# Another interleaving of two units in flight in a software-pipelined kernel

## The chip, the cores and the metric

The kernel runs on the 8 cores of one Trainium2 chip. Each core computes two of the 16 sequences on its own, with all weights; the cores exchange nothing. The time is the device time of the slowest core, in microseconds. Engines are called PE (TensorE), DVE (VectorE), ACT (ScalarE), POOL (GpSimd) and SP (SyncE, which issues the DMAs).

## The reference

Input x is 16 x 256 x 128, single precision. Two branches start from its layer norm and are added to it:

```python
xn = _layernorm(x, axis=-1)
x = x + _L0_attn_ref(xn, ...) + _L0_ffn_ref(xn, ...)

# _L0_attn_ref, the mixer: q, k, v = silu(causal_dwconv(xn @ W)), beta = sigmoid(xn @ Wb)
o_delta, _ = delta_rule(qh, kh, vh, beta, lam)   # a scan over 8 chunks of 32 tokens
short, long = fir_conv(v, fir_short_w), fir_conv(v, fir_long_w)   # 3 and 63 taps
p = fusion_gate(xn, short, long, delta, v, ...)  # mean, variance, max, norm of each stream, two-layer gate, softmax
o = p[..., 0:1] * short + p[..., 1:2] * long + p[..., 2:3] * delta + p[..., 3:4] * v
o = rms_norm(o, norm_w) @ Wo

# _L0_ffn_ref, the transformer: 6 layers, 16 heads of 64, windows of 32 tokens
for i in range(6):
    x = attn_layer(shift_tokens(x), ...) + x     # q, k normed and rotated, local softmax attention
    x = ffn_layer(shift_tokens(x), ...) + x      # norm, a * gelu(gate), second product
```

## The kernel before

A front part (`delta_mixer`) computes the norm, the mixer's projections, the inverse of its chunks and six of the eight bands of the long filter. Then `local_transformer` runs 12 **units**: unit u is sequence u % 2 in layer u // 2. Each engine has a hand-written list of calls, `body(x, y)`, which `pipeline` repeats 13 times: pass k issues calls for unit x = k (its projections, rotations, norms and scores) mixed with calls for unit y = k - 1 (its softmax, weighted values, output product and feed-forward). An engine takes its list strictly in order; every call waits on semaphores for what it needs from other engines, and returns at once where its unit does not exist. So the order of calls in the five lists is the schedule.

A unit goes like this. ACT and DVE split the input in a high and a low half (`high_half`, `low_half`). PE makes eight projections of 512 columns (`query_key` 0 to 7) and four of `value`. DVE rotates each of the eight (`rotate`, two multiplications), ACT squares it, DVE sums the squares; POOL adds the two rotated halves (`add`), and once the root is polished (`polish` 0 to 2, for chunks 0 to 3, 4 to 5, 6 to 7) it scales them (`scale`). PE turns each chunk (`turn_qk`), ACT and DVE copy it out (`turned_out`, `keys_out`). Then four steps of attention, each: `score` on PE, `top` (maximum) on DVE, `lower` on PE (subtracts it), `exp` on ACT, `total` on DVE, `norm` on POOL, `turn_probs` on PE, `probs_out` on ACT, `weigh` on PE, `heads_taken`, `turn_heads`, `heads_out`. Then `join_heads`, the norm (`attended`, `centre`, `mean`, `variance`, `floor_variance`, `polish_norm`, `spread`, `deviate`, `affine`), and the feed-forward (`ffn_in`, `gelu`, `hidden`, `ffn_out`, `layer_out`).

The second unit of each layer (1, 3, 5, 7, 9) also converts the six pieces of the next layer's weights (`next_weights`, on ACT for the high and on DVE for the low half; pieces 4 and 5 in the next pass) and scales the rotation tables (`next_rotation` on POOL). SP writes the values to memory and reads them back as windows after the value copies (`window`), and loads the next layer's weights (`next_wqkv`; in the first pass between the two windows).

The mixer's rest is spread over units by constants: the scan (`scan_read`, `scan_u`, `scan_write`, `scan_step`, eight each, `product_uw`, `product_kq`, `upper_diagonal`, `turn_w`) and the two last bands (`long_band` 6 and 7, `band_out`) in unit 0; the statistics of the four streams (`short_tap`, `sum_stream`, `centre_stream`, `square_stream`, `variance_stream`, `top_stream`, `stats_out`) in unit 1; the gate (`gate_mid`, `gate_logit`) as y in passes 2 and 3; its softmax (`gate_logits`, `exp_gate`, `gate_probs`), `mix`, `sum_mix` and `norm_mix` in unit 4, "the unit that mixes"; `turn_mix` and `project_mix` in pass 5.

The loop and two of the waits that matter:

```python
def pipeline(body):
    for k in range(UNITS_ALL + 1):
        body(Item(k), Item(k - 1))
...
need(act, S["layer_out"], (x.u - (NSEQ - 1)) * 2)      # high_half
need(dve, S["xs_hi_ready"], x.u + 1)                   # low_half
need(pe, S["maxed"], x.u * 4 + (k + 1))                # lower
```

Of the kernel before, what the change touches and what calls it, by code (L numbers as in the profile page):

```python
# [681 lines left out]
def local_transformer(nc, state, ident, f, tail, m, a, v_d, base, out_d):  # L682
# [3 lines left out]
    with ExitStack() as stack:  # L686
# [170 lines left out]
        def _(pool):  # L857
# [71 lines left out]
            def body(x, y):  # L929
                norm(y, 1)  # L930
                norm(y, 2)
                add(x, 0)
                centre_stream(x, 0)
                norm(y, 3)
                add(x, 1)
                add(x, 2)
                mix(x, 0)
                mix(x, 1)
# [3 lines left out]
                mix(x, 2)  # L942
                mix(x, 3)
                scale(x, 0)
                scale(x, 1)
                sum_mix(x)
                centre_stream(x, 3)
                add(x, 4)
                scale(x, 2)
                add(x, 5)  # L950
                scale(x, 3)
                scale(x, 4)
                next_rotation(x)
# [4 lines left out]
                scale(x, 7)  # L958
                norm(x, 0)
# [5 lines left out]
        def _(act):  # L965
# [222 lines left out]
            def body(x, y):  # L1188
                keys_out(y, 7, 1)
                probs_out(y, 0)  # L1190
                high_half(x)
                u_out(x, 0)
                u_out(x, 1)
                exp(y, 2)
                heads_taken(y, 0)
                probs_out(y, 1)
                exp(y, 3)
                heads_out(y, 0)
                square(x, 0)
                exp_gate(x)  # L1200
                heads_taken(y, 1)
                probs_out(y, 2)
                square(x, 1)
                next_weights(y, 5)
# [5 lines left out]
                square_stream(x, 0)  # L1210
                square(x, 3)
                band_out(x, 6)
                band_out(x, 7)
                heads_taken(y, 3)
                value_out(x, 0)
                value_out(x, 1)
                heads_out(y, 3)
                roots(x, 0)
                square(x, 4)
                next_weights(x, 0)  # L1220
                square_stream(x, 1)
# [5 lines left out]
                square_stream(x, 2)  # L1227
# [3 lines left out]
                square(x, 6)  # L1231
                norm_root(y)
                roots(x, 1)
                turned_out(x, 2)
                square_stream(x, 3)
# [3 lines left out]
                keys_out(x, 3, 1)  # L1239
                affine(y)  # L1240
# [7 lines left out]
                gelu(y, 2)  # L1248
                keys_out(x, 5, 0)
                keys_out(x, 5, 1)  # L1250
                next_weights(x, 3)
                mid_gelu(y, 1)
                exp_table(y)
                logits_out(y)
                exp(x, 0)
                turned_out(x, 6)
                next_weights(x, 4)
                exp(x, 1)
                keys_out(x, 7, 0)

# [985 lines left out]
```

## Time and profile before

| | us |
|---|---|
| median of 3 runs | 577.18 |
| lowest and highest run | 577.1, 581.47 |
| the profiled execution | 580.32 |
| its span, slowest core (core 1) | 578.5 |
| its span, fastest core (core 0) | 568.2 |

The profile is one execution, read on its slowest core. Times in rows are microseconds from the start of the span. Busy time of PE includes modelled ends of pipelined matmuls. "[0.92 <-DVE xs_lo L1281]" behind an instruction says that the engine stood idle for 0.92 us before it, and that a write of xs_lo by DVE at line 1281 released it; "issue" means that nothing the profile shows was waited for. L1729 is a projection, L1770 turn_qk, L1794 and L1799 a score, L1978 a long band, L1990 a scan read, L2008 and L2012 a scan write, L1295 the first half of a rotation, L1322 the first operation of a polish, L157 a conversion of weights, L1571 to L1593 the gate's softmax, L915 a mix.

### The profile page before, as it was taken

The numbers are of one execution on the slowest core, as the hardware profiler recorded it, in microseconds if no ns is written. First come the engines' busy times: TensorE is split into PE (matmuls) and PEld (weight loads), VectorE is DVE, ScalarE is ACT, GpSimd is POOL, SyncE is SP. The second block draws the span as 40 slices with busy tenths as digits, with TensorE's granted clock in tenths as the row PEclk, the third lists the DMA queues.
The fourth block names the chain that finished last, engine by engine and source line by source line (L and its number), as shares of the span: only waits on it lengthen the run. The fifth ranks groups of instructions, "written<-read, shape, count | busy, mean of one in ns | idle before, by whom it ended". The sixth has DMA issues, their size and how long they took to land.

```text
span 578.5 us, 16709 instructions; the slowest of 8 cores (568.2 to 578.5 us)
## 1 busy us (share of the span) xinstructions
PE 511.2 (88%) x6522; PEld 395.7 (68%) x6522; DVE 431.7 (75%) x959; ACT 384.3 (66%) x766; POOL 315.2 (54%) x297
## 2 busy tenths in 40 slices
PE   1976886897899999979999999999999999999965
PEld 1775654576686777666787777777778677777743
DVE  3495673898786877979879878799867998677612
ACT  2454152577778779648678776797677976877633
POOL 5162254385465666586556665675655757556400
PEclk9965886997999999989999999999999999999997
DMA  6952046222336434156334275331771422624300
GB/s 126 281 153 79 5 93 191 49 70 70 73 120 188 102 101 115 17 136 192 79 100 111 73 199 137 99 83 32 210 198 53 105 56 73 166 60 128 85 1 9
DMA packets 25373, 61.00 MB, mean 105 GB/s; under 512 B 3920, under 2 KB 7248, under 8 KB 24528
## 3 DMA queue, kind: packets, MB, share of 16 engines
q1 hardware_dynamic: 25296, 59.95, 38.7%
q8 instruction: 52, 0.85, 0.6%
q14 instruction: 25, 0.20, 0.1%
HBM read 47.09 MB, written 12.85 MB: 104 GB/s over the span
## 4 chain that ended last, share of the span: by engine, by line
PE 49%; POOL 20%; issue 14%; DVE 5%; ACT 1%; POOLq 0%; DVEq 0%; ACTq 0%
PE bank L1729 12%; POOL qk L870 9%; POOL qk L880 7%; PE bank L1848 7%; PE bank L1875 7%; PE bank L1799 4%; PE bank L1828 4%; PE bank L1770 3%; PE bank L1865 3%; PE bank L1914 2%; PE bank L1794 2%; PE bank L1809 1%; PE bank L1924 1%; POOL rot L148 1%; POOL pr L889 1%
## 5 line engine op out<-in xcount | busy, mean ns | idle before, releaser
L870 POOL TENSOR_TENSOR qk<-rot_a,rot_b 128x512 f32<-128x512 f32 x96 | 126.2, 1320 | 42.9 <-DVE rot_b L1301 27.5
L880 POOL TENSOR_TENSOR qk<-qk,rn 128x512 f32<-128x512 f32 x96 | 99.3, 1043 | 89.4 <-DVE rn L1326 87.4
L889 POOL TENSOR_TENSOR pr<-pr,prec 128x512 f32<-128x512 f32 x48 | 51.2, 1067 | 70.9 <-DVE prec L1360 70.9
L995 ACT ACTIVATE sq<-bank 128x512 f32<-128x512 f32 x96 | 57.9, 603 | 45.8 <-DVE rot_b L1301 45.4
L1729 PE MATMUL bank<-w_hi,xs_hi 128*128 128x512 f32 x144 | 70.0, 486 | 5.6 <-DVE w_lo L157 2.5
L1295 DVE TENSOR_TENSOR rot_a<-bank,rot 128x512 f32<-128x512 f32 x96 | 65.7, 684 | 10.3 <-PE bank L1729 8.7
L1770 PE MATMUL bank<-ident,qk 128*128 128x128 f32 x384 | 61.1, 283 | 7.2 <-POOL qk L880 3.7
L1770 PEld LDWEIGHTS bank<-ident,qk 128*128 128x128 f32 x384 | 46.0, 144 | 29.1 <-POOL qk L880 16.9
L1301 DVE TENSOR_TENSOR rot_b<-bank,rot 128x512 f32<-128x512 f32 x96 | 65.3, 680 | 0.0
L1309 DVE TENSOR_REDUCE ss<-sq 128x8 f32<-128x512 f32 x96 | 64.3, 675 | 1.2 <-ACT sq L995 0.5
L1015 ACT ACTIVATE kT<-bank 64x512 f32<-64x512 f32 x96 | 56.6, 589 | 7.4 <-PE bank L1770 6.3
L1729 PE MATMUL bank<-w_lo,xs_hi 128*128 128x512 f32 x144 | 59.6, 414 | 0.0
L1729 PE MATMUL bank<-w_hi,xs_lo 128*128 128x512 f32 x144 | 59.3, 412 | 0.0
L1848 PE MATMUL bank<-vw,pT 128*32 128x128 f32 x1536 | 51.9, 276 | 0.3
L1799 PE MATMUL bank<-kT,qT 128*32 128x128 f32 x1536 | 51.8, 277 | 0.0
L1799 PEld LDWEIGHTS bank<-kT,qT 128*32 128x32 f32 x1536 | 44.5, 112 | 4.7 <-issue 0.5
L1043 ACT ACTIVATE pT<-bank 128x512 f32<-128x512 f32 x48 | 29.1, 606 | 25.4 <-PE bank L1828 25.2
L1848 PEld LDWEIGHTS bank<-vw,pT 128*32 128x32 f32 x1536 | 39.0, 109 | 9.7 <-issue 6.6
L1875 PE MATMUL bank<-oT,wb 128*128 128x256 f32 x192 | 44.0, 383 | 0.7 <-ACT oT L1061 0.7
L1349 DVE TENSOR_REDUCE negmax<-bank 128x8 fp32r<-128x512 f32 x48 | 32.8, 684 | 14.3 <-PE bank L1799 13.8
L1034 ACT ACTIVATE pr<-bank 128x512 f32<-128x512 f32 x48 | 28.7, 597 | 19.9 <-PE bank L1809 19.6
L1875 PEld LDWEIGHTS bank<-oT,wb 128*128 128x128 f32 x192 | 36.9, 192 | 6.5 <-ACT oT L1061 0.9
(237 smaller groups left out, 1021.4 us busy)
## 6 DMA issues: line engine op xcount, KB each, us to landing
vw<-value_scratch SPq DMA_DIRECT2D x72, 256.0 KB, 5.0
value_scratch<-v SPq DMA_DIRECT2D x24, 512.0 KB, 3.3
stage<-in_wqkv SPq DMA_DIRECT2D x6, 1536.0 KB, 6.8
vw<-value_scratch SPq DMA_DIRECT2D x24, 192.0 KB, 4.3
wb<-in_wb_all SPq DMA_DIRECT2D x6, 576.0 KB, 6.7
wb<-in_wb_all SPq DMA_DIRECT2D x6, 512.0 KB, 4.5
pr<-in_band SPq DMA_DIRECT2D x2, 512.0 KB, 5.5
pT<-in_band SPq DMA_DIRECT2D x2, 512.0 KB, 6.4
```

The lines of the kernel that those rows point to most:

```text
L870: nc.gpsimd.tensor_tensor(qk[:, c % QK_SLOTS, :], rot_a[:, c % 2, :], rot_b[:, c % 2, :], ALU.add)\
L880: nc.gpsimd.tensor_tensor(y, y, rn[:, x.q, 8 * c:8 * c + 8].unsqueeze(2).to_broadcast([P, 8, DH]), ALU.mult).then_inc(S["scaled"], 1)
L889: nc.gpsimd.tensor_tensor(y, y, prec[:, k % 2, :].unsqueeze(2).to_broadcast([P, NPAIR, KEYS]), ALU.mult).then_inc(S["normed"], 1)
L995: nc.scalar.activation(sq[:, c % 2, :], ps_proj[c % 2][:, :], ACT.Square).then_inc(S["squared"], 1)
L1295: nc.vector.tensor_tensor(rot_a[:, c % 2, :].rearrange("p (h d) -> p h d", h=8), ps_proj[c % 2][:, :].rearrange("p (h d) -> p h d", h=8), ...
L1301: nc.vector.tensor_tensor(rot_b[:, c % 2, :].rearrange("p (h a d) -> p h a d", h=8, a=2), swapped, sin, ALU.mult).then_inc(S["rotated"], 1)
L1309: nc.vector.tensor_reduce(ss[:, 8 * c:8 * c + 8], sq[:, c % 2, :].rearrange("p (h d) -> p h d", h=8), AX.X, ALU.add).then_inc(S["summed"], 1)
L1729: mm = nc.tensor.matmul(out[:, :], x[:, q, half * P:(half + 1) * P], w[:, cols:cols + CK], start=n == 0, stop=n == 2)
L1770: mm = nc.tensor.transpose(ps_turn[:, i * P:(i + 1) * P], qk[:, c % QK_SLOTS, i * P:(i + 1) * P], ident[:, :])
L1799: mm = nc.tensor.matmul(bank[w * WIN:(w + 1) * WIN, c * P:(c + 1) * P].rearrange("p (r n) -> p r n", r=2), qT[:, 4 * e + c, q0:q0 + WIN], ...
L1848: mm = nc.tensor.matmul(ps_o[w * WIN:(w + 1) * WIN, c * P:(c + 1) * P].rearrange("p (r d) -> p r d", r=2), pT[:, k % 2, c, w * WIN:(w + 1) ...
L1875: mm = nc.tensor.matmul(ps_c[:, 0:L], wo[:, c, :], oT[:, c, :], start=c == 0, stop=c == NPAIR - 1)
```

## The change

Four of the five lists of calls change: those of POOL, ACT, DVE and PE, in this order below (indentation left out). SP's list stays. Every call that is taken out at one place is put in at another, sometimes in the next pass: a call `f(x, n)` at the end of a list that becomes `f(y, n)` at the head of it is the same call, issued after the boundary of the pass. No operation, buffer or semaphore is added or removed.

```diff
@@ -927,36 +927,36 @@
 .then_inc(S["mixed"], 1)
 
 def body(x, y):
+scale(y, 7)
+norm(y, 0)
 norm(y, 1)
+mix(x, 0)
+centre_stream(x, 0)
+mix(x, 1)
+mix(x, 2)
 norm(y, 2)
+mix(x, 3)
 add(x, 0)
-centre_stream(x, 0)
 norm(y, 3)
 add(x, 1)
+sum_mix(x)
 add(x, 2)
-mix(x, 0)
-mix(x, 1)
 centre_stream(x, 1)
 add(x, 3)
 centre_stream(x, 2)
-mix(x, 2)
-mix(x, 3)
+next_rotation(x)
 scale(x, 0)
 scale(x, 1)
-sum_mix(x)
-centre_stream(x, 3)
 add(x, 4)
 scale(x, 2)
+centre_stream(x, 3)
 add(x, 5)
 scale(x, 3)
 scale(x, 4)
-next_rotation(x)
 scale(x, 5)
 add(x, 6)
 scale(x, 6)
 add(x, 7)
-scale(x, 7)
-norm(x, 0)
 
 f.zero_rooms(nc, (4, 5))
 pipeline(body)
@@ -1186,57 +1186,63 @@
 nc.scalar.activation(tail.squares, tail.mixed, ACT.Square).then_inc(S["mixed_sq"], 1)
 
 def body(x, y):
+exp(y, 0)
+turned_out(y, 6)
+exp(y, 1)
+high_half(x)
+keys_out(y, 7, 0)
 keys_out(y, 7, 1)
+next_weights(y, 4)
+next_weights(y, 5)
 probs_out(y, 0)
-high_half(x)
+exp_gate(x)
+exp(y, 2)
 u_out(x, 0)
-u_out(x, 1)
-exp(y, 2)
+square(x, 0)
 heads_taken(y, 0)
 probs_out(y, 1)
 exp(y, 3)
+square_stream(x, 0)
 heads_out(y, 0)
-square(x, 0)
-exp_gate(x)
 heads_taken(y, 1)
+u_out(x, 1)
 probs_out(y, 2)
 square(x, 1)
-next_weights(y, 5)
 heads_out(y, 1)
 heads_taken(y, 2)
 probs_out(y, 3)
 square(x, 2)
 heads_out(y, 2)
-square_stream(x, 0)
 square(x, 3)
-band_out(x, 6)
-band_out(x, 7)
 heads_taken(y, 3)
 value_out(x, 0)
+band_out(x, 6)
+square_stream(x, 1)
 value_out(x, 1)
 heads_out(y, 3)
 roots(x, 0)
+band_out(x, 7)
 square(x, 4)
 next_weights(x, 0)
-square_stream(x, 1)
+square_stream(x, 2)
 next_weights(x, 1)
 turned_out(x, 0)
 square(x, 5)
 square_mix(x)
 next_weights(x, 2)
-square_stream(x, 2)
 square_centred(y)
 keys_out(x, 1, 0)
 keys_out(x, 1, 1)
 square(x, 6)
+square_stream(x, 3)
 norm_root(y)
+turned_out(x, 2)
 roots(x, 1)
-turned_out(x, 2)
-square_stream(x, 3)
 value_out(x, 2)
 square(x, 7)
 keys_out(x, 3, 0)
 keys_out(x, 3, 1)
+logits_out(y)
 affine(y)
 value_out(x, 3)
 roots(x, 2)
@@ -1246,17 +1252,11 @@
 mid_gelu(y, 0)
 gelu(y, 1)
 gelu(y, 2)
+mid_gelu(y, 1)
 keys_out(x, 5, 0)
 keys_out(x, 5, 1)
+exp_table(y)
 next_weights(x, 3)
-mid_gelu(y, 1)
-exp_table(y)
-logits_out(y)
-exp(x, 0)
-turned_out(x, 6)
-next_weights(x, 4)
-exp(x, 1)
-keys_out(x, 7, 0)
 
 act.wait_ge(S["prepared"], f.PREPARED)
 pipeline(body)
@@ -1622,101 +1622,101 @@
 .then_inc(S["mixer_done"], 1)
 
 def body(x, y):
+next_weights(y, 3)
 gate_logits(x)
+low_half(x)
+gate_probs(x)
+turn_mix(y)
+first_weights(x, 2)
+short_tap(x, 0)
+turn_scanned(y)
+top(y, 2)
 sum_stream(x, 0)
-sum_stream(x, 1)
-short_tap(x, 0)
-total(y, 1)
-low_half(x)
-first_weights(x, 2)
+turn_stats(y)
+top(y, 3)
+first_weights(x, 3)
+rotate(x, 0)
+first_weights(x, 4)
+first_weights(x, 5)
+upper_diagonal(x)
 turn_w(x, 0)
 turn_w(x, 1)
-first_weights(x, 3)
-upper_diagonal(x)
-first_weights(x, 4)
-first_weights(x, 5)
-scan_u(x, 0)
-turn_mix(y)
-next_weights(y, 4)
 short_tap(x, 1)
-top_stream(x, 0)
-top(y, 3)
-scan_step(x, 0)
 total(y, 2)
 short_tap(x, 2)
-rotate(x, 0)
+sum_stream(x, 1)
+next_weights(y, 4)
+scan_u(x, 0)
+scan_step(x, 0)
+next_weights(y, 5)
+top_stream(x, 0)
+sum_squares(x, 0)
+total(y, 3)
 scan_u(x, 1)
 rotate(x, 1)
-total(y, 3)
 scan_step(x, 1)
-sum_squares(x, 0)
+rotate(x, 2)
+scan_u(x, 2)
 top_stream(x, 1)
-rotate(x, 2)
-gate_probs(x)
-scan_u(x, 2)
+scan_step(x, 2)
 sum_squares(x, 1)
-scan_step(x, 2)
+rotate(x, 3)
+turn_short(x)
+variance_stream(x, 0)
+sum_stream(x, 2)
 scan_u(x, 3)
-rotate(x, 3)
-next_weights(y, 5)
-turn_short(x)
-sum_stream(x, 2)
 sum_squares(x, 2)
+sum_squares(x, 3)
 scan_step(x, 3)
-sum_squares(x, 3)
+scan_u(x, 4)
 floors(x, 0)
-scan_u(x, 4)
 scan_step(x, 4)
 sum_stream(x, 3)
 polish(x, 0)
 rotate(x, 4)
+scan_u(x, 5)
+variance_stream(x, 1)
+top_stream(x, 2)
 rotate(x, 5)
 attended(y)
-scan_u(x, 5)
 sum_squares(x, 4)
 centre(y)
-variance_stream(x, 0)
+rotate(x, 6)
 scan_step(x, 5)
-variance_stream(x, 1)
-turn_stats(y)
-rotate(x, 6)
-scan_u(x, 6)
+top_stream(x, 3)
 sum_squares(x, 5)
+variance_stream(x, 2)
+variance_stream(x, 3)
 floor_variance(y)
 floors(x, 1)
-top_stream(x, 2)
-variance_stream(x, 2)
-top_stream(x, 3)
-scan_step(x, 6)
-variance_stream(x, 3)
 rotate(x, 7)
 stats_out(x)
 polish_norm(y)
-scan_u(x, 7)
 polish(x, 1)
+scan_u(x, 6)
 sum_squares(x, 6)
 deviate(y)
 sum_squares(x, 7)
 floors(x, 2)
 turned_out(x, 4)
+norm_mix(x)
 next_weights(x, 0)
+scan_step(x, 6)
+polish(x, 2)
 next_weights(x, 1)
-norm_mix(x)
 hidden(y, 0)
-polish(x, 2)
-scan_step(x, 7)
+scan_u(x, 7)
+hidden(y, 1)
+hidden(y, 2)
 top(x, 0)
-hidden(y, 1)
-turn_scanned(x)
-add_mixer(y)
-hidden(y, 2)
+next_weights(x, 2)
 top(x, 1)
 total(x, 0)
+scan_step(x, 7)
+add_mixer(y)
 layer_out(y)
 out_add(y)
-next_weights(x, 2)
-top(x, 2)
-next_weights(x, 3)
+total(x, 1)
 
 dve.wait_ge(S["loaded_const"], 48)
 pipeline(body)
@@ -2048,66 +2048,71 @@
 mm.then_inc(S["mix_projected"], 1)
 
 def body(x, y):
+turn_qk(y, 7)
+product_kq(x)
+score(y, 2)
+turn_probs(y, 0)
+score(y, 3)
+query_key(x, 0)
 product_uw(x, 0)
+lower(y, 2)
+query_key(x, 1)
 product_uw(x, 1)
-query_key(x, 0)
-query_key(x, 1)
-product_kq(x)
-long_band(x, 6)
-long_band(x, 7)
-scan_read(x, 0)
+weigh(y, 0)
 turn_probs(y, 1)
-scan_write(x, 0)
 lower(y, 3)
 turn_heads(y, 0)
 weigh(y, 1)
+scan_read(x, 0)
+scan_write(x, 0)
 scan_read(x, 1)
 turn_probs(y, 2)
+query_key(x, 2)
 scan_write(x, 1)
-query_key(x, 2)
 turn_heads(y, 1)
 weigh(y, 2)
+scan_read(x, 2)
 turn_probs(y, 3)
 query_key(x, 3)
 turn_heads(y, 2)
-scan_read(x, 2)
+weigh(y, 3)
 scan_write(x, 2)
-weigh(y, 3)
 scan_read(x, 3)
 value(x, 0)
 scan_write(x, 3)
+long_band(x, 6)
+value(x, 1)
 scan_read(x, 4)
-value(x, 1)
+turn_heads(y, 3)
+long_band(x, 7)
 scan_write(x, 4)
-turn_heads(y, 3)
 query_key(x, 4)
-scan_read(x, 5)
 query_key(x, 5)
 join_heads(y)
+scan_read(x, 5)
 turn_qk(x, 0)
 query_key(x, 6)
 mean(y)
+turn_qk(x, 1)
+gate_logit(y)
+gate_mid(y, 0)
+variance(y)
 scan_write(x, 5)
-turn_qk(x, 1)
-project_mix(y)
-scan_read(x, 6)
-variance(y)
 query_key(x, 7)
-scan_write(x, 6)
-scan_read(x, 7)
-gate_mid(y, 0)
 turn_qk(x, 2)
 value(x, 2)
-gate_logit(y)
 turn_qk(x, 3)
+project_mix(y)
 spread(y)
-scan_write(x, 7)
+scan_read(x, 6)
 value(x, 3)
-gate_mid(y, 1)
 turn_qk(x, 4)
+scan_write(x, 6)
 ffn_in(y, 0)
+scan_read(x, 7)
 ffn_in(y, 1)
 ffn_in(y, 2)
+gate_mid(y, 1)
 turn_qk(x, 5)
 score(x, 0)
 score(x, 1)
@@ -2115,13 +2120,8 @@
 turn_qk(x, 6)
 ffn_out(y)
 lower(x, 1)
-turn_qk(x, 7)
 turn_output(y)
-score(x, 2)
-turn_probs(x, 0)
-score(x, 3)
-lower(x, 2)
-weigh(x, 0)
+scan_write(x, 7)
 
 pipeline(body)
```

## Rows read from the trace of the kernel before

**Rows 1.** The page: busy us, share, instructions; the instruction DMA queue.
```profile
PE 511.2 (88%) x6522; PEld 395.7 (68%) x6522; DVE 431.7 (75%) x959; ACT 384.3 (66%) x766; POOL 315.2 (54%) x297
...
q8 instruction: 52, 0.85, 0.6%
```

**Rows 2.** Spans and mean granted clock of the cores.
```profile
core 0: 568.2 us, clock 0.960
core 1: 578.5 us, clock 0.946
```

**Rows 3.** Core 1 by stretches: us, busy (instructions) of each engine, clock, DMA share.
```profile
57.90:108.87 50.97, 39.54 (x943) 28.24 (x940) 30.10 (x73) 19.64 (x44) 19.51 (x18) 0.81 0.37 96
108.87:156.27 47.40, 39.92 (x420) 30.92 (x420) 41.73 (x87) 35.05 (x66) 29.23 (x27) 0.93 0.25 65
236.36:280.72 44.36, 39.59 (x422) 29.87 (x423) 38.12 (x87) 28.86 (x58) 31.38 (x27) 0.96 0.49 133
394.58:432.22 37.64, 36.49 (x421) 28.46 (x421) 30.24 (x67) 28.07 (x56) 22.96 (x21) 1.00 0.56 151
432.22:470.24 38.02, 36.72 (x425) 28.55 (x421) 32.47 (x67) 30.41 (x60) 24.09 (x22) 1.00 0.32 87
```

**Rows 4.** Core 0, the same columns, its first unit.
```profile
56.38:98.57 42.19, 35.08 (x942) 24.89 (x939) 29.95 (x73) 19.54 (x44) 19.54 (x18) 0.93 0.40 114
```

**Rows 5.** PE on core 1 in time, first unit: start, us, instruction, [idle before].
```profile
61.63 1.11 PE L1978 MATMUL bank<-g_shared,pr 128*64 128x8 f32 x32
...
63.60 0.33 PE L1990 MATMUL bank<-g_state,g_wT 32*32 32x32 f32 x16
...
82.16 0.66 PE L1770 MATMUL bank<-ident,qk 128*128 128x128 f32 x4
...
83.12 0.50 PE L1729 MATMUL bank<-w_hi,xs_hi 128*128 128x512 f32 x1
...
92.72 0.43 PE L2012 MATMUL bank<-g_atT,g_ui 32*32 32x32 f32 x14 [4.84 <-issue]
...
105.45 0.40 PE L1794 MATMUL bank<-mask,ident_b 128*32 128x512 bf16 x4
```

**Rows 6.** DVE on core 1 in time, first unit.
```profile
65.28 0.68 DVE L1295 TENSOR_TENSOR rot_a<-bank,rot 128x512 f32<-128x512 f32 x1
...
77.55 0.19 DVE L1322 TENSOR_TENSOR rn_t<-rn 128x32 f32<-128x32 f32 x1 [1.29 <-ACT rn L1087]
```

**Rows 7.** SP DMA issues on core 1, first unit.
```profile
77.17 0.33 SPq L813 DMA_DIRECT2D value_scratch<-v  x1
...
81.77 0.37 SPq L793 DMA_DIRECT2D stage<-in_wqkv  x1
```

**Rows 8.** SP DMA issues on core 0, first unit.
```profile
79.92 0.38 SPq L793 DMA_DIRECT2D stage<-in_wqkv  x1
```

**Rows 9.** PE on core 0 in time, first unit.
```profile
79.63 0.66 PE L1770 MATMUL bank<-ident,qk 128*128 128x128 f32 x4
```

**Rows 10.** PE on core 1, the unit that mixes.
```profile
236.36 0.50 PE L1729 MATMUL bank<-w_hi,xs_hi 128*128 128x512 f32 x1 [0.92 <-DVE xs_lo L1281]
...
249.78 0.48 PE L1729 MATMUL bank<-w_hi,xs_hi 128*128 128x512 f32 x1 [2.49 <-DVE w_lo L157]
```

**Rows 11.** DVE on core 1, the unit that mixes.
```profile
233.68 0.70 DVE L1571 STREAM_TRANSPOSE g_shared<-g_shared 128x512 f32<-128x512 f32 x1
...
244.07 0.21 DVE L1589 TENSOR_REDUCE g_peak<-g_probs 128x16 f32<-128x64 f32 x1
...
246.68 0.22 DVE L1593 TENSOR_TENSOR g_probs<-g_probs,g_peak 128x64 f32<-128x64 f32 x1
```

**Rows 12.** POOL on core 1, the unit that mixes.
```profile
246.98 2.11 POOL L915 TENSOR_TENSOR g_shared<-g_streams,g_probs 128x512 f32<-128x512 f32 x2 [0.96 <-DVE g_probs L1593]
```

**Rows 13.** PE on core 1, a unit that converts weights.
```profile
465.17 0.66 PE L1770 MATMUL bank<-ident,qk 128*128 128x128 f32 x4 [0.24 <-POOL qk L880]
```

**Rows 14.** All conversions of the low weights: duration ns min/median/max.
```profile
L157 DVE TENSOR_TENSOR w_lo<-stage,w_hi x36: 651/774/1755, 49.0 to 479.4; 128x512 fp32r<-128x512 f32 x36
```

## The prediction

> **What bounds the kernel now.** Read the page first: PE is busy 511 of 578 us and the other engines clearly less [rows 1], so TensorE is the suspect. An average says little, so read the stretches next, one for each pass of the pipeline. A late pass takes 37.64 us with 36.49 us of PE work, clock 1.00 [rows 3]: there only 1.15 us a pass is idle, and no order of the same calls can win more than that. The first pass takes 50.97 us for 39.54 us of PE work at clock 0.81, the second 47.40, the pass that mixes the four streams 44.36 [rows 3]. Those three hold 13.3, 9.8 and 6.7 us over a late pass; the prize lies there.
>
> Then read the cores. The metric is the slowest core, here core 1 with 578.5 us, while core 0 has 568.2 [rows 2]. The first pass alone is 50.97 us on core 1 and 42.19 on core 0, at clock 0.93 instead of 0.81 [rows 3, 4]. So 8.8 of the 10.3 us between the cores are lost in one place. The timeline names it: PE stands 4.84 us for "issue" in the middle of scan_write 7, waiting for no engine [rows 5]. I read this as missing instructions: the page has 52 instruction packets for 2 x 6522 PE instructions [rows 1], so about 251 in one packet. On core 1 turn_qk 1, close to where I count the request for the packet that PE later lacked, starts 0.4 us after the load of the next layer's 1.5 MB of weights was issued (82.16 against 81.77) [rows 5, 7]. On core 0 it starts 0.3 us before that load (79.63 against 79.92) [rows 8, 9], and there is no such stall. The stall ends 10.95 us after the load's issue.
>
> **The first pass, part 1: scan and projections together.** Nothing is removed or added; every price is a wait that goes or comes. Before, VectorE takes rotate 0 only behind the first scan step, at 65.28, though its projection was done around 59.5. PE puts both late bands (32 matmuls each, 1.11 us for the first, the pair from 61.63 to 63.60) ahead of the first scan read [rows 5, 6]. After, rotate 0 stands behind only two weight conversions, the scan starts without the bands, and one or two projections lie between each read and write. I follow the chain: scan start about 61.3 instead of 63.6; then a read, a VectorE subtraction, a write and a VectorE state step for each of eight steps, with a rotation of 1.3 us beside most. The polish of the first norms, which releases all scaling on POOL, comes out near 74 instead of 77.55 [rows 6], and projection 7 near 78.5 instead of 83.12 [rows 5]. I take -4 us. Bounds: 0, if the scan's hand-overs still set the pace, and -8, the lead of the first rotation (65.28 less about 57).
>
> **The first pass, part 2: the missing instructions.** The weight load follows value 1: it is issued 4.6 us after the copy of the values to memory (77.17 to 81.77) [rows 7]. With the copy near 72.4 it comes near 77. Counting the new order in blocks of about 251, the request for the block that starts in score 0 falls near 78, so still behind the load, now on all cores. The load would be over near 77 + 10.95 = 88, and PE reaches that block near 85, since the calls that are now in front of it (turns, values, scale waits) hold fewer instructions for their time. So I expect 0 to 3 us of stall, take 2.7, and 1 us for the lower clock after it: 3.7 in place of 8.8, that is -5.1. Bounds: 0 (as long as before) and -8.8 (none).
>
> The Trainium skill, "Runtime: NRT & Kernel Launch", section "Instruction fetch mechanics", says that the sequencer fetches the next 16 KiB block through a DMA queue of its own while it executes the current one, and that the crossing is mostly hidden. The block size agrees with the 251 instructions of [rows 1]; the 4.84 us of [rows 5] say that hidden fails beside a large load. By the rule alone the stall would be nil, and the sum 3.7 us lower; I go by the row.
>
> **The pass that mixes.** Before, PE waits 0.92 us for xs_lo and 2.49 us for the last converted weights [rows 10], because gate_probs (244.07 to 246.9, seven small operations) and the rotations lie in front of that conversion on VectorE [rows 11]. After, both late conversions stand early, so the 2.49 us and the low clock that follows them go: I price that at -5, out of the 6.7 us of excess. Against it: gate_logits, low_half and gate_probs now stand in front of top 2, which the attention of the unit before waits for through lower 2. The gate chain takes 1.3 + 2.8 us by [rows 11], and PE has only projection 0 (about 0.7 us) to put there; I count +1.75 from hand-over to hand-over, plus 0.75 for the clock. The four mix multiplications, about 1 us each [rows 12], stand mostly in front of norm 2, but its sums come later than the third of them, so they add nothing. Net -2.5; bounds -5 and +3.
>
> **Passes 1 to 3.** The stream statistics keep their number on VectorE, which is busy 41.73 of 47.40 us there [rows 3]. The fourth centring on POOL now follows scale 2, and its square and variance reach VectorE just before floor_variance; by my count polish_norm, which PE waits for, is 0.7 us earlier than before all the same. The gate products fill the wait of variance in passes 2 and 3, 0.5 us each. I take -1.5; bounds -3 and +2.
>
> **The late passes.** Projections 0 and 1 now stand between the scores and weigh 0. That hides about 0.1 us. polish 2 stands before hidden 0, so the last scaling comes earlier and turn_qk 7 loses its wait on POOL (0.24 us in a converting pass, [rows 13], and about the same elsewhere). Against it, in the converting passes 5, 7 and 9, next_weights 2 stands between top 0 and top 1, and next_weights 3 in front of low_half and top 2. A conversion takes 0.65 to 1.76 us, 0.77 at the median [rows 14]. high_half, which waits for layer_out, now stands in front of the last keys, so the delay reaches score 3: +0.5 us in each. Sum 3 x 0.5 less 4 x 0.35: zero. Bounds -2.5 and +4.
>
> The Trainium skill, "SBUF — State Buffer", section "Who interferes with whom", says that a VectorE operation with two SBUF inputs contends with GpSimd reads; the spread of [rows 14] agrees with it, and the rule speaks for the long end where scale 7 runs on POOL at that time.
>
> **Sum.** -4 - 5.1 - 2.5 - 1.5 + 0 = -13.1. The profiled execution took 580.3 us, its span 578.5; 580.3 - 13.1 = 567.2. The median of the runs is 577.2, 3.1 lower; I put that down to a shorter stall in its slowest core, so the second term is worth 2 there: 577.2 - 10 = 567. I predict **567 us**.
>
> **Rivals.** (1) The gain is hidden: the scan's hand-overs set the pace of the first pass whatever stands between them, and the stall shrinks by 2 instead of 5. For it: VectorE alone is busy 30.1 us there and runs its queue in order. Against it: 8 us of lead for the first rotation. Then -13.1 + 4 + 3.1 = -6: 574.3, within 1%. (2) Slower: the two moved conversions hit POOL's work and stand fully in the way of layer_out and top 2. At 1.76 us each that is 3.5 us in five converting passes, +17.5, so 584.7; at the median it is +7.7, 574.9. It decides from 3.2 us a pass on. Against it: PE has projection 0 to put there. (3) No stall: the request falls ahead of the load or the packet comes in time, and the late passes keep their 2.5 us. Then 567.2 - 3.7 - 2.5 = 561. Core 0 speaks for it, my count against it.
>
> **Chances.** The forecast 0.50 (562 to 571), rival 1 0.22, rival 2 0.07, rival 3 0.21. About 1%, 5.8 us, is what a measurement of this kernel tells from no change; so faster by more 0.71, within 0.22, slower 0.07. The range 556 to 577 leaves out the upper part of rival 1, rival 2 and the deepest end of rival 3, some 0.2 together.
>
> **What would show it.** Right: rotate 0 near 57 and the first polish near 74 on the slowest core; an issue stall of under 3 us near score 0; the mixing pass near 42 us without a wait for w_lo; late passes within 0.3 us of 37.8 on average. Wrong: an issue stall of 5 us or more in the first pass; a converting pass above 39 us with score 3 waiting for the keys; lower 2 of the mixing pass waiting over 4 us for its maxima.

## The result, and the profile after

| | before | after |
|---|---|---|
| median of 4 runs, us | 577.59 | 572.00 |
| lowest and highest run | 577.1, 581.47 | 571.05, 573.48 |
| the profiled execution | 580.32 | 571.05 |
| its span, slowest core | 578.5 (core 1) | 569.2 (core 4) |

The ratio is 0.9891 with a 95% interval of 0.9842 to 0.994: faster by 1.1%. It was forecast at 567, so about 5 of the 10 us that I expected on the median did not come. Some runs have half of the cores over 1% longer at a lower clock (605.48 us in one case); the medians and ratios here leave them out.

The page after, which answers to [rows 1], and two of its cores, which answer to [rows 2]:

```profile
PE 502.7 (88%) x6522; PEld 389.1 (68%) x6522; DVE 438.7 (77%) x959; ACT 385.0 (68%) x766; POOL 320.8 (56%) x297
...
q8 instruction: 52, 0.85, 0.7%
```

```profile
core 0: 563.7 us, clock 0.965
...
core 4: 569.2 us, clock 0.963
```

The same 6522 matmuls take 8.5 us less of TensorE's time, because less of it runs at the lower clock (0.963 against 0.946 on the slowest core). Core 0, which in neither kernel waits for instructions in the scan or the scores, went from 568.2 to 563.7.

To see where the time went, both spans are cut where PE starts the first join_heads (L1875) of each unit: the same work lies between two cuts in both kernels. Columns: us, PE busy (instructions), granted clock, DMA share, GB/s. First the kernel before, core 1:

```profile
0.00:123.65 123.65, 89.37 (x1854) 0.82 0.43 115
123.65:169.01 45.36, 39.41 (x421) 0.92 0.29 77
169.01:208.95 39.94, 39.28 (x429) 1.00 0.49 138
208.95:253.46 44.51, 39.71 (x425) 0.97 0.37 93
253.46:293.27 39.81, 37.61 (x421) 0.99 0.47 129
293.27:331.28 38.01, 37.28 (x429) 1.00 0.35 93
331.28:555.65 224.37, 215.07 (x2501) 1.00 0.41 111
555.65:578.50 22.85, 13.46 (x48) 0.85 0.02 6
```

Then the kernel after, core 4:

```profile
0.00:115.19 115.19, 83.17 (x1854) 0.88 0.45 123
115.19:161.72 46.53, 39.95 (x421) 0.93 0.35 103
161.72:201.78 40.06, 39.52 (x429) 1.00 0.41 107
201.78:244.03 42.25, 38.31 (x425) 1.00 0.42 118
244.03:283.95 39.92, 36.92 (x422) 1.00 0.41 107
283.95:322.67 38.72, 37.25 (x429) 1.00 0.42 122
322.67:546.94 224.27, 214.73 (x2502) 1.00 0.39 106
546.94:569.20 22.26, 12.83 (x48) 0.81 0.02 6
```

Row by row: -8.5 up to the first heads; **+1.2** to the second; +0.1; -2.3 where the mixing stands; +0.1; **+0.7** from the fifth heads to the sixth; -0.1 over six passes; -0.6 at the end. Sum -9.3, which is 578.5 less 569.2. Two rows, in bold, went clearly the wrong way, and the experiments are mostly about them.

The first unit after, PE on core 4 (start, us, instruction, [idle before]), which answers to [rows 5]:

```profile
62.30 0.33 PE L1990 MATMUL bank<-g_state,g_wT 32*32 32x32 f32 x16 [1.11 <-DVE g_wT L1452]
...
78.67 0.51 PE L1729 MATMUL bank<-w_hi,xs_hi 128*128 128x512 f32 x1
...
89.86 1.72 PE L1799 MATMUL bank<-kT,qT 128*32 128x128 f32 x28 [1.93 <-issue]
...
97.52 0.40 PE L1794 MATMUL bank<-mask,ident_b 128*32 128x512 bf16 x4
```

DVE there, which answers to [rows 6], and SP's issues, which answer to [rows 7]:

```profile
57.71 0.69 DVE L1295 TENSOR_TENSOR rot_a<-bank,rot 128x512 f32<-128x512 f32 x1 [4.66 <-PE bank L1729]
...
74.20 0.18 DVE L1322 TENSOR_TENSOR rn_t<-rn 128x32 f32<-128x32 f32 x1
```

```profile
72.98 0.33 SPq L813 DMA_DIRECT2D value_scratch<-v  x1
...
78.84 1.06 SPq L793 DMA_DIRECT2D stage<-in_wqkv  x1
```

The scan starts at 62.30 (63.60 before), the first polish is at 74.20 (77.55), projection 7 at 78.67 (83.12), score 3 at 97.52 (105.45). The wait for instructions is 1.93 us in score 0, where it was 4.84 in scan write 7 (on core 1 before). Five of the eight cores have it in score 0 (0.28 to 1.93 us), three have none.

The unit that mixes, PE on core 4, which answers to [rows 10]:

```profile
227.40 0.50 PE L1729 MATMUL bank<-w_hi,xs_hi 128*128 128x512 f32 x1 [0.45 <-DVE xs_lo L1281]
...
230.15 0.48 PE L1809 MATMUL bank<-negmax,ident_r 128*128 128x512 f32 x1 [1.79 <-DVE negmax L1349]
```

The wait of 2.49 us for w_lo is gone and xs_lo costs 0.45 instead of 0.92, but lower 2 now waits 1.79 us for its maxima, behind the gate's softmax.

The second pass, PE on core 4 and then ACT, and below them the same score 0 on core 0 of the kernel before:

```profile
136.73 0.40 PE L1794 MATMUL bank<-mask,ident_b 128*32 128x512 bf16 x4 [2.95 <-ACT gate L1116]
136.94 1.53 PE L1799 MATMUL bank<-kT,qT 128*32 128x128 f32 x32
...
138.65 1.96 PE L1799 MATMUL bank<-kT,qT 128*32 128x128 f32 x32
```

```profile
131.53 1.28 ACT L1155 ACT_TABLE_LOAD   x1
132.83 0.32 ACT L1156 ACTIVATE g_stat<-g_powers 128x64 f32<-128x64 f32 x1
133.16 1.28 ACT L1158 ACT_TABLE_LOAD   x1
134.45 1.28 ACT L1102 ACT_TABLE_LOAD   x1
135.74 1.20 ACT L1116 ACTIVATE gate<-bank,par_all 128x256 f32<-128x256 f32 x3
```

```profile
135.74 0.40 PE L1794 MATMUL bank<-mask,ident_b 128*32 128x512 bf16 x4 [2.31 <-ACT gate L1116]
135.96 1.06 PE L1799 MATMUL bank<-kT,qT 128*32 128x128 f32 x32
```

After, score 0 waits 2.95 us for the last gelu, which stands behind three table loads of 1.28 us; the 32 matmuls that follow take 1.53 and 1.96 us where they took 1.06. Before, the wait was 2.31 us and the scores behind it ran at 1.06. The granted clock around this wait, core 4 after:

```profile
133.50:136.70 3.20, 0.27 (x3) 1.00 0.58 134
136.70:138.20 1.50, 1.47 (x36) 0.72 1.07 229
138.20:140.50 2.30, 2.30 (x44) 0.50 0.63 126
```

PE is busy 0.27 of 3.20 us, and then the clock falls to 0.50, its level of 1.2 GHz, for the scores. It does not fall on every core: on core 3 score 0 waits 2.96 us, its matmuls take 1.06, and the second pass takes 45.05 us, as on core 0 before. On core 7, with a wait of 2.14 us, it takes 45.35. The six cores whose scores run slowly take 46.50 to 46.68.

A late pass that converts, PE on core 4, in place of [rows 13]: turn_qk 7 no longer waits, and score 3 does.

```profile
458.12 0.40 PE L1794 MATMUL bank<-mask,ident_b 128*32 128x512 bf16 x4 [0.30 <-issue]
```

### The profile page after: what moved, and what is told of

Its sections match the earlier page's. It is cut to its first block, busy times and chain, and to the rows that moved or that the text cites. A ratio compares the mean times of both kernels' runs of the same rounds, so it can differ in the third digit from the quotient of the medians.

```text
span 569.2 us, 16709 instructions; the slowest of 8 cores (563.7 to 569.2 us)
## 1 busy us (share of the span) xinstructions
PE 502.7 (88%) x6522; PEld 389.1 (68%) x6522; DVE 438.7 (77%) x959; ACT 385.0 (68%) x766; POOL 320.8 (56%) x297
## 4 chain that ended last, share of the span: by engine, by line
PE 55%; DVE 13%; issue 9%; POOL 8%; ACT 5%; POOLq 0%; ACTq 0%; DVEq 0%
PE bank L1729 11%; PE bank L1848 7%; PE bank L1875 6%; PE bank L1799 6%; PE bank L1914 5%; PE bank L1770 4%; PE bank L1828 4%; PE bank L1865 4%; POOL qk L870 3%; POOL qk L880 3%; PE bank L1794 2%; DVE rot_b L1301 2%; PE bank L1924 2%; PE bank L1809 2%; DVE rot_a L1295 2%
## 5 line engine op out<-in xcount | busy, mean ns | idle before, releaser
L870 POOL TENSOR_TENSOR qk<-rot_a,rot_b 128x512 f32<-128x512 f32 x96 | 124.6, 1303 | 38.3 <-DVE rot_b L1301 21.6
L880 POOL TENSOR_TENSOR qk<-qk,rn 128x512 f32<-128x512 f32 x96 | 102.3, 1076 | 60.0 <-DVE rn L1326 58.0
L889 POOL TENSOR_TENSOR pr<-pr,prec 128x512 f32<-128x512 f32 x48 | 54.3, 1132 | 87.0 <-DVE prec L1360 86.7
L1729 PE MATMUL bank<-w_hi,xs_hi 128*128 128x512 f32 x144 | 67.9, 471 | 1.9 <-ACT sq L995 1.3
L1770 PE MATMUL bank<-ident,qk 128*128 128x128 f32 x384 | 59.0, 276 | 3.0 <-POOL qk L880 1.9
L1729 PE MATMUL bank<-w_lo,xs_hi 128*128 128x512 f32 x144 | 57.6, 400 | 0.0
L1729 PE MATMUL bank<-w_hi,xs_lo 128*128 128x512 f32 x144 | 57.4, 399 | 0.0
L1799 PE MATMUL bank<-kT,qT 128*32 128x128 f32 x1536 | 53.8, 282 | 1.9 <-issue 1.9
L1799 PEld LDWEIGHTS bank<-kT,qT 128*32 128x32 f32 x1536 | 46.4, 114 | 6.2 <-issue 2.3
L1875 PE MATMUL bank<-oT,wb 128*128 128x256 f32 x192 | 43.5, 379 | 0.7 <-ACT oT L1061 0.7
L1357 DVE TENSOR_REDUCE psums<-pr 128x8 f32<-128x512 f32 x48 | 32.7, 681 | 10.7 <-ACT pr L1034 10.4
L1875 PEld LDWEIGHTS bank<-oT,wb 128*128 128x128 f32 x192 | 36.3, 190 | 6.3 <-ACT oT L1061 0.9
```

Of the source, the lines that this page charges most:

```text
L870: nc.gpsimd.tensor_tensor(qk[:, c % QK_SLOTS, :], rot_a[:, c % 2, :], rot_b[:, c % 2, :], ALU.add)\
L880: nc.gpsimd.tensor_tensor(y, y, rn[:, x.q, 8 * c:8 * c + 8].unsqueeze(2).to_broadcast([P, 8, DH]), ALU.mult).then_inc(S["scaled"], 1)
L1729: mm = nc.tensor.matmul(out[:, :], x[:, q, half * P:(half + 1) * P], w[:, cols:cols + CK], start=n == 0, stop=n == 2)
L1770: mm = nc.tensor.transpose(ps_turn[:, i * P:(i + 1) * P], qk[:, c % QK_SLOTS, i * P:(i + 1) * P], ident[:, :])
L1799: mm = nc.tensor.matmul(bank[w * WIN:(w + 1) * WIN, c * P:(c + 1) * P].rearrange("p (r n) -> p r n", r=2), qT[:, 4 * e + c, q0:q0 + WIN], ...
L1875: mm = nc.tensor.matmul(ps_c[:, 0:L], wo[:, c, :], oT[:, c, :], start=c == 0, stop=c == NPAIR - 1)
```

## The experiments

Each is timed beside the kernel before (577.2 to 578.2 us in these comparisons). Two measures are used besides the time: the mean over the eight cores of the start of the first join_heads (**first heads**) and of the time from there to the second (**second pass**), read from PE's timeline of each core of the profiled execution.

| kernel | time, us | first heads | second pass |
|---|---|---|---|
| before | 577.59 | 117.31 | 45.41 |
| after | 572.00 | 112.13 | 46.21 |
| before, load late | 575.95 | 115.22 | 45.23 |
| before, all transfers late | 577.21 | 118.14 | 45.18 |
| first pass alone | 572.14 | 112.09 | 45.37 |
| mixing alone | 576.75 (one run) | 118.07 | 45.03 |
| after, load late | 569.53 | 112.18 | 45.35 |
| after, tables late | 569.77 | 112.76 | 44.18 |
| load, tables and keys | 567.30 | 111.26 | 44.07 |

First heads scatter: two more kernels below whose first unit is that of after (in one of them but for a single call of ACT) came to 113.80 and 114.43, so a difference of 2 us there, taken from one kernel against one, decides nothing. The second pass scatters less (46.37 and 46.25 in those two).

**The first pass alone.** The kernel before, with each engine's new order for the calls of unit 0 only. Sketch of the edit, on all four engines (calls of unit 0 that the new list leaves for later are issued at the start of the next pass, which is not shown):

```diff
 def body(x, y):
-    old_list(x, y)
+    if x.u == 0:
+        new_own(y); new_list(x, y)
+    else:
+        old_list(x, y)
```

> The new order in the first pass alone; from the second pass on every engine takes the old lists, and the calls that the new list would have left for later are issued between the two in the old order. My theory, that the gain of the change is in the first pass and that the second pass of the new order gives some of it back: join_heads of unit 0 starts about 8 us earlier than before on the slowest core and 3.5 to 4.5 us earlier on a core without a stall, and no later pass differs by over 0.5 us; time 568 to 571, a little under the whole change. Rival, that the first pass gains only together with the new second pass, because its calls flow over: under 2 us are left of the gain.

Measured: 572.14 us, ratio 0.9906 (0.988 to 0.9932), a little above the 568 to 571 that I expected. First heads at 112.09 on average, as after (112.13). The passes behind are those of before: on core 4 45.06, 39.92, 44.91, 40.08, 38.04. So the first unit alone gives all of the change's gain on the median, and what the rest of the change wins and loses cancels within the noise of the two intervals.

**The mixing alone.** The same sketch with `x.u == 4`.

> The new order in the fifth pass alone, the one that mixes; all others have the old lists, with the calls in between issued as needed. My theory: from join_heads of unit 2 to that of unit 4 the sum of two passes falls by 2 to 2.5 us as in the whole change (44.51 + 39.81 to 42.25 + 39.92), the wait of 2.49 us for w_lo is gone, and a wait of PE for the maxima of unit 3 of 1 to 3 us is there in its place; nothing else moves, time 575. Rival, that the gain there comes from the passes around it: no gain, 577.

Measured: from the third heads to the fifth 82.96 us on average over the cores, against 84.51 before and 82.18 after: -1.6 of the -2.3. The other passes are those of before, 38.05 from the fifth heads to the sixth among them. The time, 576.75 in one run, where I expected 575, can't be told from before; first heads were late in it (118.07).

**The load late, in the kernel before.** One move in SP's list:

```diff
 window(x, 0)
+window(x, 1)
 if x.u == 0:
     next_wqkv(x)
-window(x, 1)
```

> The kernel before, with one edit: in the first pass the load of the next layer's weights is issued after the second window of values instead of before it. My theory, that PE lacks instructions because their packet waits behind that load: no issue stall in scan write 7 on any core (before 4.84, 2.83, 2.00 and 2.38 us on cores 1, 3, 5 and 6, none on the other four), spans of all cores within 3 us of each other and near 568 to 570 us, and the time 6 to 8 us lower, 569 to 572 us. Rival, that the dense small matmuls of the scan outrun the fetch by themselves: the stalls stay on about half of the cores and the time stays at 577.

Measured: 575.95 us, ratio 0.9964 (0.9935 to 0.9994). The stall in scan write 7 shrank, from 0.73 to 4.84 us on five cores to 0.18 to 1.75, but six of the eight cores have one. PE's waits on core 1 (us in total, times, longest):

```profile
PE bank L2012 <- issue: 1.8, 1, 1.8
```

So the load of 1.5 MB is a part of what the packet waits behind, not all: I expected 569 to 572, and that was a miss. The stall on core 1 ends at 88.36; the four windows of the values were issued from 79.33 on and landed between 83.4 and 88.6, the load only came at 95.96.

**All transfers late, in the kernel before.** The windows of unit 0 wait as well, so that no large transfer is under way during the last scan steps:

```diff
+if x.u == 0:
+    need(sp, S["v_out"], 4)
 window(x, 0)
+window(x, 1)
 if x.u == 0:
     next_wqkv(x)
-window(x, 1)
```

> The kernel before, with one change on the queue of SyncE in the first unit: the first copy of the values and its windows wait until all four value pieces are out, and the load of the next layer's weights follows behind all the windows. So no large transfer is under way when TensorE asks for the instructions of the last scan steps and scores; with only the load put late the stall had shrunk to 0 to 1.8 us on eight cores. Theory (the packet of instructions queues behind whatever bulk transfer is under way, windows included): no stall of over 0.3 us in scan write 7 on any core, heads 0 start at 112 to 115 us on all of them, median 572 to 575 unless weigh 0 now waits for the windows. Rival (the packet is late for another reason, the dense small instructions of the scan): 0.5 to 2 us of stall remain on half of the cores, and the median stays at 576 or above.

Measured: no wait for issue in scan write 7 on any core; the largest left in a scan write at all is 0.4 us. But weigh 0 and a later weigh now wait for the windows, 1.83 and 3.86 us on core 2 (line numbers are two higher here):

```profile
PE bank L1850 <- DMA vw<-value_scratch: 5.7, 2, 3.9
...
PE bank L2010 <- issue: 0.4, 1, 0.4
```

First heads came at 118.14, no earlier than before, and the time stayed at 577.21 (0.9951 to 0.9999). On core 6, where the windows delayed weigh 0 by only 0.5 us, they came at 112.91, as on the cores of before without a stall (112.99 on core 7).

The profile also has the packets of the instruction queue. From the packet that starts at 73 to 76 us to the next it is 6.5 to 7.6 us on the eight cores here. In the kernel before it is 7.9 to 8.5 us on the three cores without a stall (0, 2 and 7) and 9.8 to 14.9 on the five with one; the later the packet, the longer the stall, up to core 1, where none starts between 75.46 and 90.33 us and the load lands at 92.97. In the kernel after it is 14.05 us on core 4. That the packet of instructions stands behind bulk transfers that are under way is shown by this; that moving the transfers is free is not so.

**The load late, after.** The first of these two edits on the changed kernel.

> The changed kernel with the same edit as the one before. My theory: the stall in score 0 (1.93 us on core 4, 1.0 on cores 1 and 2) goes, no core is more than 2 us above the others, and the slowest core's span falls from 569.2 to 564 to 566, the time to about 567. Rival, that the stall of the changed kernel costs nothing since the next wait ends last anyway: time and spans as in the changed kernel, 572.

Measured: 569.53 us, ratio to before 0.9848 (0.9801 to 0.9894). The wait in score 0 is gone on all cores, and four have one of 0.6 to 1.8 us in weigh instead. First heads did not come earlier than in the one profile of after (112.18 against 112.13); the second pass took 45.35 instead of 46.21, since the scores keep their speed on seven of the eight cores. On five of the seven score 0 waits only 1.80 to 2.25 us, on cores 0 and 7 it waits 2.95 and 2.96, as in after. Why the load's place should decide the wait and the clock there stays open. I had expected about 567: half of that came by the medians, and the interval overlaps that of after (0.9842 to 0.994).

**The tables late, after.** ACT's norm_stream (unit 1 only) goes behind the gelus, and the load of the exp table falls out there, since norm_stream ends with it:

```diff
 roots(x, 2)
-norm_stream(x)
 gelu_table(y)
 gelu(y, 0)
...
-exp_table(y)
+norm_stream(x)
+exp_table(y, x)   # not where x.u == STATS
```

> The changed kernel with ScalarE's norm_stream (two table loads of 1.28 us each and a square root of 0.32) moved from ahead of the gelu table to just ahead of the exp table; one table load of three falls out, since norm_stream ends with the exp table. Theory: score 0 of the second pass waits 2.96 us for the last gelu and the granted clock falls behind it; without the 2.9 us in front the wait is under 0.5 us, the second pass (46.5 us from heads to heads) takes 43 to 44.5 and the median falls 2 to 3 us below the changed kernel, to 569 to 570. Rival: exp 0 or the stream norms become late instead (the square root is done about 3 us later), the pass stays at 46 or above.

Measured: 569.77 us, ratio to before 0.9849 (0.9815 to 0.9883). The second pass took 44.18 on average, 43.75 to 43.77 on five cores, 2.0 below after and 1.2 below before. PE on core 4:

```profile
133.91 0.40 PE L1794 MATMUL bank<-mask,ident_b 128*32 128x512 bf16 x4
134.13 1.05 PE L1799 MATMUL bank<-kT,qT 128*32 128x128 f32 x32
```

Score 0 waits for nothing the view marks, and its matmuls take 1.05 us. This settles the +1.2 of the second pass: the norm came earlier as forecast, and the gelu tables behind two others did not. Against cores of after whose clock held (45.05 on core 3) the wait itself was worth 1.3 us, against those whose clock fell (46.5) wait and clock together 2.8.

**The mixing product back.** project_mix on PE stands ahead of variance again.

```diff
+project_mix(y)
 variance(y)
...
 spread(y)
-project_mix(y)
```

> The changed kernel with one call of TensorE put back: project_mix of the older unit stands ahead of variance again, not behind turn_qk 3. It runs in one unit only, so only one pass can change. Theory: in the changed kernel that pass (from the fifth heads to the sixth) took 38.72 us, 0.7 more than the 38.01 before, because the mixing product no longer fills the wait for the variance; put back, the pass takes 37.9 to 38.2 and all other passes stay within 0.1. Rival: the 0.7 come from the rotations or conversions that stand in another order on VectorE in that pass; then it stays at 38.7.

Measured: the pass stayed at 38.69, the time at 572.15 (one run). My theory fell, and the rival pointed the right way. PE's timeline of the changed kernel (core 4) shows the wait in that pass at score 3:

```profile
307.09 0.40 PE L1794 MATMUL bank<-mask,ident_b 128*32 128x512 bf16 x4 [0.91 <-ACT kT L1015]
```

**High half back.** ACT's high_half behind the last keys, as before the change.

```diff
 exp(y, 1)
-high_half(x)
 keys_out(y, 7, 0)
 keys_out(y, 7, 1)
+high_half(x)
```

> The changed kernel with ScalarE's high_half behind the last keys again, as it was before the change. Theory: the wait of 0.24 to 0.30 us ahead of score 3 in the late passes comes from keys 7 standing behind high_half, which waits for the layer's output; it goes, and the late passes take 37.3 to 37.5 and 37.75 to 38.0 us (converting). Rival: xs_hi then comes late for projection 0 or for low_half, which stands in front of the third maxima, and a pass takes 0.3 to 1 us more.

Measured: the wait ahead of score 3 is gone; passes without conversions take 37.24 (37.53 after), those with them 37.98 as after, the pass from the fifth heads to the sixth 38.70 as after. In that one PE now waits for xs_lo in front of projection 0 (core 0); DVE and POOL beside it:

```profile
307.54 0.50 PE L1729 MATMUL bank<-w_hi,xs_hi 128*128 128x512 f32 x1 [0.71 <-DVE xs_lo L1281]
```

```profile
305.66 0.64 DVE L157 TENSOR_TENSOR w_lo<-stage,w_hi 128x512 fp32r<-128x512 f32 x1
306.22 1.26 DVE L1281 TENSOR_TENSOR xs_lo<-state,xs_hi 128x256 fp32r<-128x256 f32 x1
```

```profile
305.82 1.38 POOL L889 TENSOR_TENSOR pr<-pr,prec 128x512 f32<-128x512 f32 x1 [1.39 <-DVE prec L1360]
```

xs_lo stands behind the conversion that the change put ahead of it, and takes 1.26 us beside a norm of POOL. The time, 572.1 in one run, says nothing finer.

**That conversion moved too.** High half back, tables late, and DVE's next_weights 3 behind top 3; once with the load in its place, once with the load late.

```diff
-next_weights(y, 3)
 gate_logits(x)
 low_half(x)
...
 top(y, 3)
+next_weights(y, 3)
```

> The changed kernel with three reorderings together: norm_stream behind the gelus (as tried alone), high_half behind the last keys (as tried alone), and VectorE's fourth weight conversion behind the fourth maxima, where it no longer stands ahead of low_half. Theory: the second pass takes 43.8 us as with the first edit alone, the late passes without conversions 37.24 us as with the second; the converting ones, which gained nothing with high_half alone since projection 0 then waited 0.71 us for xs_lo behind that conversion, come down from 37.98 to 37.3 to 37.6, and the pass between heads 5 and 6 from 38.7 to 38.0. Four converting passes of 0.4 to 0.7 give 2 us over the edit alone: 566.5 to 568. Rival: the conversion that is moved then stands in front of something else that TensorE waits for (a rotation, the third projection), and the converting passes stay at 37.9 or more.

> The same three reorderings, and the load of the next layer's weights behind all windows of the first unit besides. Theory: the late load takes the stall of 0.5 to 2 us in score 0 away, as it did alone, and the second pass is at 43.8 us anyway, so the two gains overlap in part: 1 to 2 us below the version with the load in its place, 565 to 567. Rival: what the late load won alone lay wholly in the second pass (46.5 to 45.0 us), where the moved table loads have already won it; then both versions take the same within 0.5 us.

Measured: 569.67 us (0.9832 to 0.9906) and, with the load late, 567.71 (0.9814 to 0.9879); both lie above the ranges that I had given, by 1.7 and 0.7 us. The pass from the fifth heads to the sixth came down to 38.0 to 38.1, as before the change: keys behind high_half and xs_lo behind the conversion were its +0.7. But the two late converting passes rose from 37.98 to 38.24. One of them with the load late, core 1, on PE, ACT and DVE:

```profile
380.00 0.66 PE L1865 MATMUL bank<-ident,o_tok 128*128 128x128 f32 x4 [0.47 <-ACT o_tok L1052]
```

```profile
378.86 0.60 ACT L995 ACTIVATE sq<-bank 128x512 f32<-128x512 f32 x1 [1.21 <-DVE rot_b L1301]
```

```profile
376.95 0.68 DVE L157 TENSOR_TENSOR w_lo<-stage,w_hi 128x512 fp32r<-128x512 f32 x1
```

The conversion now stands in front of the first rotation on DVE, whose square stands in front of heads_taken on ACT, and turn_heads on PE waits 0.47 us for that. In the version below, with the conversion ahead of low_half, the same square waits 0.65 instead of 1.21 us, and PE waits 0.20 us for xs_lo and not for o_tok. This is the rival of the first of the two expectations. The edit won 0.7 us in one pass and lost 0.26 in each of two, besides what it lost around the mixing (below). On the load's place the five profiles with the load where the change has it give first heads at 113.27 on average, the three with the load late (the one below among them) 111.66: 1.6 us. About 0.7 of it are the waits for instructions themselves, 0.95 us on average over the cores against 0.28; the rest is not explained.

**Load, tables and keys.** The load late, the tables late and high_half back, on the changed kernel, without that conversion's move.

> The changed kernel with the late load, norm_stream behind the gelus and high_half behind the last keys, and VectorE's fourth conversion left where the change has it. Theory: moving that conversion won 0.7 us in the pass between heads 5 and 6, but cost 0.26 us in each of three converting passes (38.24 for 37.98) and about 1 us in the two passes around the mixing (43.2 + 40.2 for 42.9 + 39.3), so that without it the spans are about 1 us below those of the version with all four edits: cores at 560.5 to 564.5, time 565.5 to 567.5. Rival: the difference in the mixing passes came from the clock and not from the order; then the two versions agree within 0.5 us.

Measured: 567.3 us (565.87 to 569.26), ratio to before 0.981 (0.9781 to 0.9839): faster than the change (0.9842 to 0.994), and 4.7 us by the medians. Two of its cores:

```profile
core 2: 560.9 us, clock 0.962
...
core 6: 565.5 us, clock 0.964
```

The converting passes are at 37.98 again (one of them at 38.78 on cores 6 and 7). The two passes around the mixing together take 82.14 to 82.41 us on five cores and 83.44 to 83.50 on the other three, where the granted clock in the first of the two is 0.92. With the conversion moved they take 83.32 to 83.40 on all cores of both versions, also where the clock is 1.00 throughout (core 0 with the load late), while core 6 here takes 82.20 at 1.00. So the order is worth 1.1 us there, and on three cores the clock takes it back. The time does not show it: 567.3 and 567.71 differ by 0.4 us where about 1 was expected, and the intervals of the ratios overlap.

## Why the prediction was right or wrong

**Scan and projections together: right.** Forecast -4; core 0, without that stall in both kernels, reaches its first heads at 109.64 instead of 113.35, -3.7. The times on the way (57, 74 and 78.5 forecast for rotate 0, the polish and projection 7) came as 57.71, 74.20 and 78.67. Only the scan started later than I had put it, at 62.30 for 61.3.

**The missing instructions: right in size on the slowest core, half right in cause.** Forecast -5.1; the first heads of the slowest cores moved by 8.5, less the 3.7 that is 4.8. A stall of 1.93 us came in score 0 where 2.7 was forecast near it: the load was over at 89.03 for a forecast of 88, and PE stood from 87.93 where I had put 85. I put the stall down to the weight load alone; with the load late it was still up to 1.75 us, and it went on all cores only when the windows waited too. In the scan and the scores the packet's crossing is hidden to 0.4 us as long as no bulk transfer is under way, and there what I cited from the Trainium skill, "Runtime: NRT & Kernel Launch", section "Instruction fetch mechanics", agrees with the trace; beside such transfers the stalls of up to 1.75 us (windows) and 4.84 us (load) decide.

**The mixing pass: right.** Forecast -2.5, came -2.3 in the pass that mixes and +0.1 behind it (core 1 before, core 4 after), and -2.4 in both together on core 0. The two parts are as forecast: w_lo no longer waited for, and lower 2 late, by 1.79 us for a forecast of 1.75.

**Passes 1 to 3: wrong in sign, the step that failed.** Forecast -1.5, came +1.3. "By my count polish_norm, which PE waits for, is 0.7 us earlier": the norm did come earlier, from the first heads to the feed-forward it is 15.33 instead of 16.85 us (core 0). What I left out is what stands behind the norm: score 0 needs the banks that gelu frees, and gelu stands behind three table loads on ACT. An earlier PE waits longer there, 2.96 us for 2.31 on core 0, so score 0 is only 0.9 us earlier (21.52 us after the first heads for 22.39). That 0.9 is lost again by the second heads even where the clock held (45.05 on core 3 after, as on core 0 before); which wait takes it is not shown. On six cores the granted clock fell behind the wait, to 0.72 and 0.50 on core 4, where the matmuls of scores 0 and 1 take 1.53 and 1.96 us instead of 1.06, and that is what turned nothing into +1.2. Taking the tables away brought the second pass from 46.21 to 44.18.

**The late passes: near, with one row missed.** Forecast 0 (-2.5 to +4), came +0.6: +0.7 in the pass from the fifth heads to the sixth and -0.1 over the six behind it. The mechanism that I gave (high_half in front of the last keys, reaching score 3) is there, at 0.24 to 0.30 us in late passes and 0.91 in that one, where I had counted 0.5 in converting passes only. My sum had no term for that pass by itself.

**The sum.** Against the profiled execution -13.1 was forecast and -9.3 came; the gap of 3.8 is passes 1 to 3 (2.8), the late passes (0.6) and the first unit (0.6); the rest cancels. On the median I had taken -10 and -5.6 came. Core 0, free of that stall, shows -4.5 for all terms but the stall, which leaves about 1 us of the median for the stall where I had put 2. So 572.0 lies 1 us above the 562 to 571 that I had given the forecast, and it is not rival 1 that put it there: the gain of the scan came in full, and passes 1 to 3 ate into it.

## What to carry to other kernels

An earlier operation is worth what its successor can use: follow the released work on to the next wait of the bound engine, table loads included, before a gain is booked. When each engine takes its calls in a fixed order, test a reordering stage by stage; here the first unit alone gave the whole median gain, and three single moves on top of the change gave 4.7 us more. Put bulk transfers where the bound engine's instruction fetch does not cross them, and price what waits for them instead.

## What had not been expected

- A VectorE subtraction of two SBUF inputs (xs_lo), 0.37 to 0.43 us in all units before, took up to 1.27 us after, when it fell beside a POOL operation, which took 1.38 us itself instead of 1.04. This agrees with the Trainium skill, "SBUF — State Buffer", section "Who interferes with whom". With high_half back it took 0.98 at the median, wherever the conversion stood.
- Instruction packets wait behind small transfers too: with the weight load out of the way, the windows of 256 KB still cost up to 1.75 us.
- The length of a wait of PE did not decide alone whether the clock fell behind it. A wait of 2.95 or 2.96 us ahead of score 0 was followed by the lower clock on cores 0, 1, 4 and 5 of after, and by full speed on core 3 and, with the load late, on cores 0 and 7. In the kernel before 2.31 us on core 0 left full speed, while on core 7, after 2.38 us, matmuls of the scores took 1.96 us instead of 1.06. What decides was not settled.
